# Attention in halves: p_lo's products moved behind p_hi's in the inner slots, and another order of the prologue

## What was changed

In the slots 1 to 14 of each half, TensorE waits for p_hi, does the two p_hi products of all four accumulators, then waits for p_lo and does the four p_lo products; the slots 0 and 15 keep the old order. In the prologue ScalarE copies the scores ahead of the roots; VectorE does one conversion between the maximum and `relative`, three behind the token bias (before: four ahead of the score copy, two behind the bias); and 6 conversions instead of 8 stand ahead of the first half, the others following one in each slot.

```diff
-        EARLY = 2 * STAGES
+        EARLY = STAGES + 2
...
-            for p in range(STAGES, 2 * STAGES + 2):
+            for p in range(STAGES, 2 * STAGES):
                 load_adj(p)
             save_rows(0)
             load_rows(0, 1)
-            for p in range(2 * STAGES + 2, STAGES + EARLY):
+            for p in range(2 * STAGES, STAGES + EARLY):
                 load_adj(p)
...
             def step(g, s):
                 n = g * SLOTS + s
-                pe.wait_ge(lo_ready, n + 1)
+                at_edge = s in (0, SLOTS - 1)
                 if n == 0:
                     pe.wait_ge(rows_copied, HT // QUAD)
...
-                for ig in range(2):
-                    for k in range(KF):
-                        a = ig * KF + k
+                tiles = [(ig, k) for ig in range(2) for k in range(KF)]
+
+                def product(a, gs, ps, **ends):
+                    ig, k = tiles[a]
+                    return pe.matmul(acc[a][:, :], gs[:, s, k * P:(k + 1) * P], ps[:, n % PRING, ig * 512:(ig + 1) * 512],
+                                     skip_group_check=True, **ends)
+
+                if at_edge:
+                    pe.wait_ge(lo_ready, n + 1)
+                    for a in range(len(tiles)):
                         if s == 0 and g:
                             pe.wait_ge(acc_taken, (g - 1) * 4 + a + 1)
-                        cols = slice(k * P, (k + 1) * P)
-                        ins = slice(ig * 512, (ig + 1) * 512)
-                        for i, (gs, ps) in enumerate(((g_hi, p_hi), (g_lo, p_hi), (g_hi, p_lo))):
-                            done = pe.matmul(acc[a][:, :], gs[:, s, cols], ps[:, n % PRING, ins],
-                                             start=(s == 0 and i == 0), stop=(s == SLOTS - 1 and i == 2),
-                                             skip_group_check=True)
-                        done.then_inc(group_done, 1)
+                        product(a, g_hi, p_hi, start=(s == 0), stop=False)
+                        product(a, g_lo, p_hi, start=False, stop=False)
+                        product(a, g_hi, p_lo, start=False, stop=(s == SLOTS - 1)).then_inc(group_done, 1)
+                else:
+                    pe.wait_ge(hi_ready, n + 1)
+                    for a in range(len(tiles)):
+                        product(a, g_hi, p_hi, start=False, stop=False)
+                        product(a, g_lo, p_hi, start=False, stop=False)
+                    pe.wait_ge(lo_ready, n + 1)
+                    for a in range(len(tiles)):
+                        product(a, g_hi, p_lo, start=False, stop=False).then_inc(group_done, 1)
...
             act.wait_ge(const_zero, 13)
+            copy_scores(0)
             act.wait_ge(mv_ready, BT)
             act.activation(std1[:, :], mv1[:, :, 1], ACT.Sqrt, bias=eps[:, 0:1]).then_inc(std1_ready, 1)
-            copy_scores(0)
...
-            for p in range(STAGES):
-                convert(p)
             score_copy(0)
             token_rstd(0)
             score(0)
             score_top(0)
+            convert(0)
             relative(0)
             row_bounded(0)
             token_scale(0)
             token_mean(0)
             token_bias(0)
-            for p in range(STAGES, STAGES + 2):
+            for p in range(1, STAGES):
                 convert(p)
...
-            for p in range(STAGES + 2, EARLY):
+            for p in range(STAGES, EARLY):
                 convert(p)
```

## The program it belongs to

```python
h = layernorm(x) @ W                       # x: 8 x 2048 x 256
e = leaky_relu(h @ a1 [:, None] + h @ a2 [None, :], 0.2)
x = x + elu(softmax(where(adj > 0, e, -9e15)) @ h)
f = layernorm(x)                           # router: top 2 of 6 experts
top_w, top_i = top_k(softmax(relu(f @ w1 + b1) @ w2 + b2), 2)
out = x + sum over the 2 chosen experts of softmax(top_w) * expert_mlp(f)
```

## Where the time went without the edit

| what | value |
|---|---|
| median of 3 runs | 1774.64 us (1773.94 to 1777.53) |
| profiled execution, time | 1774.01 us |
| profiled execution, span | 1772.2 us |
| PE busy | 1651.6 us (93%) |
| DVE busy | 1545.8 us (87%) |
| ACT busy | 1259.2 us (71%) |
| attention products (L640), x3072 | 775.9 us, first at 37.2, last at 1015.7 us |

### Its profile

The page is one execution under the profiler, slowest core; times in us unless marked ns, Lnnn a source line. Parts: engine busy times, 40 slices in busy tenths (PEclk is TensorE's granted clock), DMA queues, the critical chain, the costliest instruction groups (busy, mean ns, idle before and its releaser), DMA issues. The chain is left out here.

```text
span 1772.2 us, 32173 instructions
## 1 busy us (share of the span) xinstructions
PE 1651.6 (93%) x9396; PEld 1357.3 (77%) x9397; DVE 1545.8 (87%) x3582; ACT 1259.2 (71%) x2102; POOL 793.4 (45%) x577
## 2 busy tenths in 40 slices
PE   3899999999999999999999956999999999999995
PEld 3687777877877877877778845788888888888884
DVE  6999889989989989899899786788888888888884
ACT  3458668577676776786686644778788788778884
POOL 1000004314512531442344266677776677665776
PEclk9999999999999999999999977999999999999998
DMA  7732424434335244334323156576666566566664
GB/s 260 271 112 94 124 72 143 143 99 152 123 117 159 84 155 135 106 132 153 99 86 127 63 202 230 112 132 110 101 122 111 99 114 119 98 108 119 107 101 53
DMA packets 149502, 223.58 MB, mean 126 GB/s; under 512 B 14368, under 2 KB 116896, under 8 KB 149408
## 3 DMA queue, kind: packets, MB, share of 16 engines
q1 hardware_dynamic: 97280, 152.11, 27.0%
q0 software_dynamic: 52128, 70.30, 22.6%
HBM read 131.01 MB, written 91.35 MB: 125 GB/s over the span
## 5 line engine op out<-in xcount | busy, mean ns | idle before, releaser
L640 PE MATMUL acc<-arena 128*128 128x512 f32 x3072 | 775.9, 404 | 24.9 <-DVE arena L1045 22.9
L640 PEld LDWEIGHTS acc<-arena 128*128 128x128 f32 x3072 | 570.5, 189 | 169.3 <-DVE arena L1045 32.9
L1772 POOL DMA_INDIRECT out<-bytes,token x276 | 458.7, 1662 | 194.9 <-issue 105.6
L578 POOL DMA_INDIRECT lists<-xrow,pos x224 | 287.2, 1282 | 542.2 <-DVE xrow L1259 477.9
L823 ACT ACTIVATE arena<-q,faint 128x1024 fp32r<-128x1024 f32 x256 | 294.2, 1150 | 128.5 <-DVE q L1038 127.2
L1045 DVE SCALAR_TENSOR_TENSOR arena<-q,faint,arena 128x1024 fp32r<-128x1024 f32 x256 | 325.8, 1273 | 0.1
L1038 DVE SCALAR_TENSOR_TENSOR q<-r_row,bent,bytes 128x1024 f32<-128x1024 f32 x256 | 325.3, 1271 | 0.4
L1858 ACT ACTIVATE relu<-ps_a,bias 128x512 f32<-128x512 f32 (+1 forms) x280 | 191.7, 685 | 69.9 <-DVE bias L1900 38.9
L1934 DVE TENSOR_TENSOR a_lo<-relu,a_hi 128x512 fp32r<-128x512 f32 (+1 forms) x280 | 190.3, 680 | 35.5 <-ACT a_hi L1860 28.3
L1860 ACT ACTIVATE a_hi<-ps_a,bias 128x512 fp32r<-128x512 f32 (+1 forms) x280 | 190.3, 680 | 0.0
L1822 PE MATMUL ps_y<-arena,a_hi 128*128 x1104 | 179.5, 284 | 0.0
(11 more groups left out here) (245 smaller groups left out, 2452.4 us busy)
## 6 DMA issues: line engine op xcount, KB each, us to landing
bytes<-lists SPq DMA_DIRECT2D x70, 520.0 KB, 4.9
xbuf<-x SPq DMA_DIRECT2D x56, 512.0 KB, 4.0
xres<-x SPq DMA_DIRECT2D x32, 512.0 KB, 5.1
xrow<-adjT SPq DMA_DIRECT2D x32, 512.0 KB, 6.0
out<-xres SPq DMA_DIRECT2D x32, 512.0 KB, 3.1
xT_tok<-xT SPq DMA_DIRECT2D x56, 256.0 KB, 3.7
r_row<-row_terms SPq DMA_DIRECT2D x15, 512.0 KB, 4.1
out<-bytes,token POOLq DMA_INDIRECT x276
```

Of the source, the lines that this page charges most:

```text
L578: pool.indirect_dma_start(A["lists"], bass.IndirectOffsetOnAxis(ap=pos_of(g)[:, u, k:k + 1].bitcast(U32), axis=0), rows_of(n)[:, u % QUAD, ...
L640: done = pe.matmul(acc[a][:, :], gs[:, s, cols], ps[:, n % PRING, ins], start=(s == 0 and i == 0), stop=(s == SLOTS - 1 and i == 2), skip_ ...
L1772: pool.indirect_dma_start(A["out"], bass.IndirectOffsetOnAxis(ap=token[:, s, h, u:u + 1].bitcast(U32), axis=0), y[:, s, h, u, :], None, bo ...
```

## On the chip

The edit hardly moved the run time (-0.25%).

| | before | after |
|---|---|---|
| median, same chip | 1775.57 us (1772.88 to 1779.29, 10 runs) | 1771.53 us (1769.70 to 1773.08, 10 runs) |
| ratio, 95% interval | | 0.9975 [0.9967, 0.9983] |
| profiled span | 1772.2 us | 1769.2 us |
| first and last attention product start | 37.2, 1015.7 us | 34.0, 1011.9 us |

The change makes the kernel faster by 4.0 us, where 13 to 14 were forecast. Attention starts 3.2 us earlier and its last product 3.8 us earlier, so of the gain in the steady part almost nothing arrived.

The account below looks back on a forecast made before the run. The prediction took TensorE to bound steady attention and VectorE the stretch before 100 us. Steady 9, first half 1 and prologue 4 made 14 us, less 1 for transfers: 1761.5 us, range 1753 to 1769.

Parts of the forecast that it names:

- The step that failed: Steady attention: TensorE starts on p_hi in 14 of 16 slots, winning 9 us of its 12.4 us waits for p_lo.
- The prologue: Before attention: `relative` 2.5 us earlier, plus about 1.3 us from conversions moved or filling VectorE's wait; together 4 us.
- the 2.5 and 3.8 given: Prologue: `relative` comes 2.5 us earlier with copy and turn done ahead, 3.8 if the table load runs ahead too.
- The small terms: First half's new product order gives about 1 us; less 1 us for transfers that do not keep up.
- For the first half 1 us: First half, which stays VectorE's: the new product order gives only about 1 us, most lost at the edge slot.
- adjacency loads that come later: Prologue's adjacency loads, released later, may not keep up: 1 us taken off the sum.
- The other side: 224 inner slots: four extra bank changes at 25 ns each add 22 us, giving 1784 us; slower 0.06.

## Looking back

### Why the prediction was wrong

**The main cause.** In each of the seven odd halves that prepare a next batch, the pace was not set by TensorE's waiting for p_lo but by a loop around it. TensorE turns the row terms in slot 9, and VectorE waits for that, 3.7 us in six of the seven. VectorE then works without idle time; in the six, some 13.6 us later, ScalarE waits for it a last time and works on without idle time, two table loads of 1.28 us among it, up to its drain of the accumulators, and TensorE's next half needs the drain. From the turn to the next half's first product the loop took 24.85 us before and 24.84 after; in the first odd half it is shorter, and also the same in both kernels. Letting TensorE start on p_hi without p_lo moved its wait from p_lo (12.4 to 4.1 us in all) to the drain (1.6 to 10.7 us), and the time stayed: with the new order of the products alone the kernel took 1775.98 us against 1774.83, ratio 1.0008 [0.9999, 1.0017]. With the turn alone moved to slot 8 it took 1755.12 us, ratio 0.9888, and the waits for p_lo fell to 0.5 us in the old order.

**The step that failed.** The prediction took 9 of the 12.4 us of waits for p_lo as won, because each wait was shorter than the eight products that could now be done first, and because "VectorE has slack enough not to fall further behind". The first half of that was nearly right: the waits for p_lo fell to 4.1 us, though some stayed in inner slots, 0.33 us in slot 13 of the half shown. The second was read from a mean, VectorE 92.26 of 100 us busy. Its idle time in these 100 us lies ahead of the stretch in question, 3.67 us of it in one wait; in the 24 us behind that wait VectorE has none. And the wait that counts last is not for VectorE's p_lo but for ScalarE's drain, which the prediction left out. An engine that runs ahead and is held until the other has caught up has slack in the mean and none where it counts. The term was 9 us and the new order alone won nothing (between 0.2 us faster and 3.0 us slower by the interval of the run).

**The prologue: the mechanism was right, and so was the total.** Predicted were 4 us. `relative` came 3.11 us earlier, between the 2.5 and 3.8 given; the rest, some 0.9 us, came by the drain of the first half, which stood at 96.00 for 100.01 us, 4.0 earlier, and with the prologue's edits alone at 95.99. That kernel took 1771.79 us against 1774.83, ratio 0.9981 [0.9972, 0.999], 3.0 us less (1.8 to 5.0); as the new order alone won nothing, the prologue accounts for the whole measured gain, within these intervals. The roots' table load did run ahead of the statistics, but the 3.8 us given for that case were not reached: the copy paid for a load of its own first, 1.28 us, and VectorE then waited 0.79 us for the turn of the scores behind it. The Trainium skill, "ScalarE: Activation LUTs", section "What ACT_TABLE_LOAD costs", gives about 1283 ns for one load whatever the set; the trace agrees, with 1.28 us for each of the three in the prologue.

**The small terms.** For the first half 1 us was given to the order of the products; its drain came at 99.87 for 100.01 us with that order alone, so 0.1. One us was taken off for adjacency loads that come later; nothing of that size was seen, since the first half kept its whole lead.

**The other side.** The price of four extra changes of accumulator in a slot, put at 25 ns each and up to 22 us, is not there. With the turn moved, where TensorE waits for next to nothing, the stretch from slot 11 through the next half's first slot takes 21.79 us in the old order and 21.76 in the new, where 0.4 us more would be due at that price for its four inner slots; the kernels without and with the change differ by 3.6 us in favour of the new one.

**What stays open.** The loop was shortened at its start alone. ScalarE's part of it, some 10 us with the two table loads, lies on the same path; no run took a load out of it.

### What to carry to other kernels

Before a wait is counted as a gain, follow what ends it back until the chain closes: if it leads, over other engines, to an earlier instruction of the waiting engine itself, the loop has a length, and reordering the waiting engine's work between its two ends only renames the wait. The engine's share of busy time over a hundred microseconds doesn't tell this. One long wait just ahead of a stretch without idle time does: here it was worth 19.7 us by one slot's shift of an instruction of 0.27 us. The Trainium skill, "Perfetto Trace Analysis", section "Optimization Strategy", advises to find the gaps of the engine that matters, to see what blocks there, and to make that start sooner; these runs agree, with 19.7 us, but the thing to start sooner was not the work of VectorE that the wait named: it was TensorE's own turn of the row terms, for which VectorE had waited.

### What was not expected of the hardware

A wait costs more than the idle time that the trace shows for it. TensorE's projections behind slot 10 and behind the next half's first slot, in the kernel before:

```profile
256.46 1.03 PE L653 MATMUL z<-wc,U 128*128 128x258 f32 x4
257.85 3.02 PE L640 MATMUL acc<-arena 128*128 128x512 f32 x12 [0.35 <-DVE arena L1045]
...
281.29 1.03 PE L653 MATMUL z<-wc,U 128*128 128x258 f32 x4
```

The same with the turn moved in the kernel before:

```profile
254.32 1.03 PE L653 MATMUL z<-wc,U 128*128 128x258 f32 x4
255.00 3.10 PE L640 MATMUL acc<-arena 128*128 128x512 f32 x12
...
276.11 1.03 PE L653 MATMUL z<-wc,U 128*128 128x258 f32 x4
```

Without a wait the products start 0.68 us after the start of the projection, inside the time that the trace gives its last product; with a wait shown as 0.35 us they start 1.39 us after it, 0.71 later. Over the stretch it is 24.83 us against 21.79: 3.04 us where the waits shown add up to 2.04. Six such halves make 18 us, and the first odd half, whose stretch is 22.15 us against 20.54, gives 1.6 more; the last product came 19.1 us earlier (996.6 for 1015.7). That is why the moved turn won more than the waits' sum.

The granted clock of the first slots also differed, and the end of the half shows no effect of it. TensorE by stretch (length, busy us, granted clock, DMA share, GB/s), before and then after:

```profile
35.00:40.00 5.00, 2.82 (x7) 0.60 0.04 14
...
65.00:70.00 5.00, 4.89 (x51) 1.00 0.79 251
```

```profile
35.00:40.00 5.00, 5.00 (x18) 1.00 0.46 102
...
65.00:70.00 5.00, 3.23 (x40) 0.84 1.04 379
```

In both kernels TensorE had stood idle for about 5.1 us before its first attention product. Yet the granted clock stood at 0.50, the lower of the two levels (1.2 of 2.4 GHz), from 36 to 42 us in the one, and in the other only from 69 to 71 us, where TensorE had waited for 1.48 us and 0.28 us just before. The first drain came the prologue's 4.0 us earlier all the same. VectorE was busy for 25.00 of 25.00 us from 50 to 75 us and for 24.96 from 75 to 100 us in the kernel after, so it sets the pace there.
